# Expert tiles taken alternately from the first and the second half, so that each weight slot follows one half

## What was changed

Step 2a now works on tile a of the first half, step 2a + 1 on tile a of the second half. The table `order` holds the tile number of each step. The tables of tokens and experts are built by comparing with it. In the first expert layer the result of a step is stored to the rows of its tile, so the order of the rows in DRAM is what it was. In the second the rows are added at their tokens' places, by tables that follow from the same comparison.

```diff
+        order, order_b = k.sb(f"{name}_order", [1, tiles]), k.sb(f"{name}_order_b", [P, tiles], BF16)
...
-                    sp.dma_start(ys[bass.ds((i - 1) * (2 * P) + s * P, P), :], yb[:, s, :]).then_inc(s_st[s], 16)
+                    sp.dma_start(ys[bass.ds((i - 1) * P + s * (tiles // 2 * P), P), :], yb[:, s, :]).then_inc(s_st[s], 16)
...
-                        t = tiles - 2 + s
-                        sp.wait_ge(s_yb, t + 3)
-                        sp.dma_start(ys[t * P:(t + 1) * P, :], yb[:, s, :]).then_inc(s_st[s], 16)
+                        at = (s + 1) * tiles // 2 * P
+                        sp.wait_ge(s_yb, tiles + 1 + s)
+                        sp.dma_start(ys[at - P:at, :], yb[:, s, :]).then_inc(s_st[s], 16)
...
+                for s in range(2):
+                    half = slice(s * tiles // 2, (s + 1) * tiles // 2)
+                    v.tensor_copy(order[:, :].rearrange("p (a s) -> p a s", s=2)[:, :, s], c.iota[0:1, half])
+                    last = v.tensor_copy(order_b[:, :].rearrange("p (a s) -> p a s", s=2)[:, :, s], c.iota_b[:, half.start + 1:half.stop + 1])
+                st.link(last)
...
-                    v.tensor_tensor(tile_hit[:, q, :, :], bc(c.iota_b[:, 1:tiles + 1].unsqueeze(1), hits),
+                    v.tensor_tensor(tile_hit[:, q, :, :], bc(order_b[:, :].unsqueeze(1), hits),
...
-                st.link(v.tensor_tensor(done[:, :, :], bc(c.iota[0:1, 0:tiles].unsqueeze(2), [1, tiles, ne]),
+                st.link(v.tensor_tensor(done[:, :, :], bc(order[:, :].unsqueeze(2), [1, tiles, ne]),
```

## The computation

```python
# layer 0: 16 experts, hidden 512, relu; layer 1: 8 experts, hidden 1024, gelu; 3125 tokens of 256
topk_vals, topk_idx = jax.lax.top_k(gate_logits, 2)
topk_w = jax.nn.softmax(topk_vals, axis=-1)
h = relu(einsum('bsh,ehf->bsef', x, w1) + b1)
expert_out = einsum('bsef,efh->bseh', h, w2) + b2
sel = take_along_axis(expert_out, topk_idx[:, :, :, None], axis=2)
moe = sum(topk_w[..., None] * sel, axis=2)
```

## Baseline

| | |
|---|---|
| median time of 3 runs | 3221.86 us (3220.52 to 3225.44) |
| the profiled execution | 3217.36 us, span 3215.6 us |
| TensorE matmul busy in the span | 2350.0 us (73%) |
| VectorE, ScalarE, GpSimd busy | 53%, 45%, 62% |
| first expert layer, weight products | 1143.2 to about 1447 us |
| second expert layer, weight products | 2771.6 to 3193.9 us |

### One profiled run, no edit

One profiled execution on the slowest core, in us unless ns is written; L12 is line 12 of the kernel. 1 busy time (PEld: TensorE's weight loads), 2 busy tenths in 40 slices (PEclk: granted clock), 3 DMA queues, 4 the chain that ended last, 5 costly groups with the idle time before them and its releaser, 6 DMA issues. The chain is left out here.

```text
span 3215.6 us, 47717 instructions
## 1 busy us (share of the span) xinstructions
PE 2350.0 (73%) x11533; PEld 1764.9 (55%) x11533; DVE 1709.3 (53%) x4536; ACT 1456.0 (45%) x3766; POOL 1981.9 (62%) x1949
## 2 busy tenths in 40 slices
PE   1549999989996378870266666666666676599997
PEld 1226666767785377760144444444344445599996
DVE  6659898757786410006555566666566565411110
ACT  0246776655663223323544444444444434355553
POOL 1647777567776776646477777777777770133332
PEclk9979999999997589995576667666777667799998
DMA  6657777578887666673577777777777761563233
GB/s 215 227 162 223 221 229 208 173 232 262 253 258 223 221 209 201 190 232 105 174 211 200 204 204 204 202 205 204 201 206 209 203 170 59 172 182 89 49 76 65
DMA packets 366312, 605.79 MB, mean 188 GB/s; under 512 B 82338, under 2 KB 235179, under 8 KB 363280
## 3 DMA queue, kind: packets, MB, share of 16 engines
q0 software_dynamic: 100528, 266.63, 31.6%
q1 hardware_dynamic: 247008, 313.90, 30.5%
q10 hardware_dynamic: 18544, 22.59, 2.1%
HBM read 443.45 MB, written 164.32 MB: 189 GB/s over the span
## 5 line engine op out<-in xcount | busy, mean ns | idle before, releaser
L659 POOL DMA_INDIRECT agg_r_rows<-h_table,parts_and_x x832 | 837.6, 1007 | 290.2 <-issue 212.4
L715 PE MATMUL agg_r_sums<-agg_r_rows,agg_r_onehot 128*128 128x257 f32 x1664 | 685.4, 560 | 371.9 <-DVE agg_r_rows L697 329.9
L715 PEld LDWEIGHTS agg_r_sums<-agg_r_rows,agg_r_onehot 128*128 128x128 f32 x1664 | 417.4, 275 | 623.1 <-issue 548.0
L626 ACT ACTIVATE agg_r_gap<-iota,parts_and_x 128x128 f32<-128x128 f32 x832 | 286.8, 392 | 472.1 <-PE agg_r_sums L715 445.5
L697 DVE TENSOR_TENSOR agg_r_rows<-agg_r_rows,agg_r_rel 128x514 f32<-128x514 f32 x416 | 290.5, 698 | 297.5 <-DMA agg_r_rows<-h_table,parts_and_x 296.3
L688 DVE TENSOR_TENSOR acc<-acc,agg_r_sums 128x257 f32 (+1 forms) x836 | 353.7, 423 | 138.7 <-issue 57.9
L1555 POOL DMA_INDIRECT rl_buf<-r_table,kinds x288 | 320.5, 1113 | 136.0 <-issue 76.4
L1955 PE MATMUL f_pH<-f_xT,f_w 128*128 128x128 f32 x2816 | 352.4, 283 | 24.6 <-DMA f_w<-in_L_ffn_w 15.7
L1955 PEld LDWEIGHTS f_pH<-f_xT,f_w 128*128 128x128 f32 x2816 | 338.5, 197 | 55.1 <-issue 16.4
L1974 PE MATMUL f_pY<-f_w,f_hT 128*128 128x256 f32 x1408 | 329.0, 384 | 19.6 <-DMA f_w<-in_L_ffn_w 19.4
L2040 ACT ACTIVATE f_hT<-f_pH,f_b 128x128 f32<-128x128 f32 x704 | 198.3, 373 | 301.5 <-PE f_pH L1955 301.2
(11 more groups left out here) (404 smaller groups left out, 3502.6 us busy)
## 6 DMA issues: line engine op xcount, KB each, us to landing
agg_r_rel<-relation_rows SPq DMA_DIRECT2D x404, 260.0 KB, 3.2
relation_rows<-rl_buf SPq DMA_DIRECT2D x144, 260.0 KB, 3.4
relation_rows<-rm_buf SPq DMA_DIRECT2D x140, 260.0 KB, 3.2
relation_rows<-f_rr_buf POOLq DMA_DIRECT2D x64, 260.0 KB, 2.8
f_w<-in_L_ffn_W SPq DMA_DIRECT2D x28, 512.0 KB, 5.8
f_w<-in_L_ffn_W SPq DMA_DIRECT2D x14, 1024.0 KB, 5.6
agg_r_rows<-h_table,parts_and_x POOLq DMA_INDIRECT x832, 3.5
f_w<-in_L_ffn_w SPq DMA_DIRECT2D x38, 256.0 KB, 4.3
```

The source lines that it names most:

```text
L626: last = nc.scalar.activation(gap[:, n % HOT, t, :], c.iota[:, 0:P], ACT.Abs, bias=c.tab["b_near"][:, bass.ds(g * 2 + t, 1)])
L659: pool.indirect_dma_start(rows[:, n % SLOTS, t, :], None, table, bass.IndirectOffsetOnAxis(ap=indices[:, t:t + 1], axis=0)).then_inc(s_row ...
L715: last = nc.tensor.matmul(sums[:, (2 * n + t) % BANKS, 0:used], onehot[:, n % HOT, t, :], rows[:, n % SLOTS, t, 0:used], start=True, stop= ...
```

## Measured

The kernel needs nearly the same time, 0.41% less.

The changed kernel took 3210.01 us (median of 7 runs, 3204.38 to 3212.71) beside 3221.86 us for the kernel before. The ratio is 0.9959, 95% interval 0.9948 to 0.9971: 11.9 us less, faster by 0.41%. Its profiled execution took 3209.41 us, with a span of 3207.6 us (3215.6 us before). That pair differs by 8.0 us and not by 11.9, since single executions of one kernel lie up to 8.3 us (changed) and 11.5 us (before) apart.

A forecast was written before the change was run, and what follows sets the result against it. The prediction took TensorE as the bound in the second expert layer (0 us gained) and its 35.1 us of weight waits as on the path in the first. Terms -13, -11 and +2 summed to -22 us: 3200 us, range 3191 to 3213.

The forecast's parts named there:

- its two large terms: First expert layer: seven slot loads fewer, 13 us less, and half the waits of the remaining 12 loads gone, 11 us less.
- The second layer gives nothing: Second expert layer: TensorE is the bound, so fewer weight loads free DMA time but no time on the path, 0 us.
- The gain is waits for weights in the first layer, and all of these waits lie on the path: First expert layer: TensorE waits 35.1 us for weights, all on the path, since everything else there follows the tiles.
- Seven loads fewer take away 13 us: First expert layer: 12 slot loads instead of 19, from an estimated 11 experts in use, at 1.85 us of waiting each.
- The price of a load: First expert layer: 35.1 us of TensorE's waits for weights over 19 slot loads, 1.85 us of waiting for each.
- The remaining loads mostly come alone, get twice the room, and half of their waits go, 11 us: First expert layer: the remaining 12 slot loads, 22 us of waits, mostly come unpaired with about twice the room, saving 11 us.
- The added VectorE work and crowding at GpSimd, 2 us back: Small extra VectorE operations beside a matmul that VectorE waits for, plus a little GpSimd crowding, cost 2 us.
- The way to a slower time: Loads pair up at neighbouring steps, waits stay 35 us, late gathers add some 7 us: 3229 us; chance of slower 0.03.

## Looking back

### Why the forecast held in its range, and which of its terms missed

**The main cause.** In the first expert layer of both kernels SyncE sets the pace. For each tile it reads a table four times, takes two branches, stores a result and, where the expert changes, issues three weight transfers. It waits for nobody (one wait of 0.2 us from 1165 to 1425 us before, none from 1158 to 1436 us after). A round without a load takes it 4.2 us, where TensorE needs 3.8 to 3.9 us, and a slot load (one slot filled with one expert's weights) takes it 1.9 us more. The new order makes 15 slot loads in that layer instead of 19: 4 x 1.9 = 7.6 us by that estimate, 8.7 us measured on the layer's stretch, of which 7.2 us show as fewer waits of TensorE for weights (35.1 before, 27.9 after). With all reloads of that layer left out, the new order and the old took the same time within the intervals (ratios to the kernel before of 0.988 [0.986, 0.99] and 0.9884 [0.9865, 0.9902]). A tile without a load takes as long in both orders (4.23 and 4.27 us), so the order acts through the reloads. With two of SyncE's four table reads left out for each tile without a load, the changed kernel took 3189.06 us (0.9888 of the kernel before, some 23 us less than with all four), with the same number of loads. With two more reads for each tile it took 3277.89 us.

**The forecast was 3200 us, 22 us less than before; 3210 us came, 11.9 less.** The sum was nearly twice the gain, and its two large terms missed on the same side. The time fell into the range because the range reached up to 3213 us, and not because the terms held.

**The second layer gives nothing: right.** The prediction counted 0 there, since TensorE was busy throughout. The new order in that layer alone gave a ratio of 0.9992 [0.9981, 1.0002], with 9 slot loads instead of 14.

**The gain is waits for weights in the first layer, and all of these waits lie on the path: the first half right, the second not.** The stretch of that layer shortened by 8.7 us in the trace, of which 7.2 us are these waits. About 3 us of the medians' 11.9 us are not placed by the pair of traces; single executions scatter by more. But the path runs through SyncE. When all reloads were left out in the old order, 35.1 us of waits for weights went and 9.9 us of waits for SyncE came in their place.

**Seven loads fewer take away 13 us: wrong in size.** The step guessed 11 experts in use from the 19 loads. They could also come from more experts with a single tile each, and did: 15 loads in the new order, one more than the experts in use, so 14 experts, of which only 5 had two or more tiles (14 + 5 = 19). (One more, since an expert is cut by the middle: the old order makes no load near its middle tile, none from 1267.5 to 1316.5 us.) Where an expert has one tile, the old order loads it once as well, and the new order saves nothing. Four loads fewer at 1.85 us give 7.4 us; the waits fell by 7.2. The price of a load held, but for another reason than the one given: it is close to the 1.9 us that SyncE spends on a load.

**The remaining loads mostly come alone, get twice the room, and half of their waits go, 11 us: this step failed.** The 15 loads left wait 27.9 us, 1.86 us each, against 1.85 us before: nothing went. Few of them came alone: of the 13 reloads two came right at the start, six at every other step from 1286 us on and four at neighbouring steps from 1366 us on. And room did not help the one that did. The step took the landing of paired loads as what is waited for, but landing was not the limit (median 4.3 us for a half before and after). SyncE falls behind while it has nothing to load, and reaches the first load after a quiet stretch just when TensorE runs dry. One such load came alone, 6.5 us after its slot was free, and TensorE waited 4.05 us for it, longer than for any load in the old order (3.4 us). The two loads that follow a quiet stretch hold 8.4 of the 27.9 us. With fewer reads they cost 0.4 us, the waits fell to 14.2 us in all, and there the new order was worth 17.1 us of the stretch (292.5 against 275.4 us) instead of 8.7. There SyncE has time to spare in tiles without a load (it waits 14.3 us for TensorE's second product from 1165 to 1270 us), so spread loads find it free, while a round with loads at neighbouring steps still takes it 6.1 us. With one more read in each of a tile's two weight steps the waits put down to the weights' DMA rose to 47.0 us, with the same loads.

**The added VectorE work and crowding at GpSimd, 2 us back: right in that they are small.** GpSimd's busy time in the stretch is 189 us in every kernel, and no new wait for gathered rows appeared (12.7 us before, 12.4 us after, once, at the start). The first product started 1.0 us later in the trace of the changed kernel; a single pair of traces doesn't tell that from scatter.

**The way to a slower time did not come.** It needed loads that pair up and gathers that come late. The four loads at neighbouring steps from 1366 us on cost what such loads cost before, about 2 us each; the gathers were not late.

**What the prediction left out: the clock.** The same 1662 matmuls were busy for 264.33 us before, 262.62 after, and 253.57 us with fewer reads. In the changed kernel TensorE stood still for 4.34 us before the product at 1290.01 us. Here are the windows of a quiet stretch and of the one behind that wait (window, length, busy us of PE, PEld, DVE, ACT and POOL with instructions, granted PE clock, DMA share, GB/s):

```profile
1207.00:1215.00 8.00, 7.62 (x52) 6.62 (x51) 0.85 (x2) 2.80 (x12) 6.44 (x8) 1.00 0.59 186
...
1289.90:1294.00 4.10, 3.99 (x19) 4.02 (x20) 0.00 (x0) 0.10 (x1) 0.00 (x0) 0.50 0.42 149
```

The granted clock is 1.00 in the first and 0.50 in the second, 2.4 and 1.2 GHz, and the 16 matmuls behind the wait took 3.75 us, not 2.02:

```profile
1290.01 3.75 PE L1956 MATMUL f_pH<-f_xT,f_w 128*128 128x128 f32 x16 [4.34 <-DMA f_w<-in_L_ffn_w]
```

The Trainium skill, "TensorE: Matmul & The Clock Gate", section "What's actually happening", describes the two states, 1.2 and 2.4 GHz, set by how busy TensorE has been; the trace agrees, with 0.50 and 1.00. From the changed kernel to the one with fewer reads the stretch lost 24.5 us: 13.7 of waits for weights, 2.4 of waits for SyncE and 9.1 of matmul time, less 0.7 of other waits that rose. That the slower products lengthened the layer is not shown by this: SyncE went on without a pause beside them, and time that TensorE loses while SyncE is behind comes off its next wait.

### What to carry to other kernels

Before giving a transfer more room, compare the moment of its issue with the moment its buffer came free: a gap there (6.5 us here) is the issuing engine's lateness, and better spread transfers do not cure it. Then ask for the issuing engine's own waits: if it has none, it sets the pace, whatever the waits of the others are put down to. And when estimating how often a rare event comes from a count alone, work out both ends of what the count allows (here 10 to 16 experts in use, 16 being all there are) and not the convenient one.

### What the runs showed of the hardware that was not expected

- A table read on SyncE, with its register work and check, takes about 0.6 us from one to the next, of which the load itself is 0.27 us. Rows of the changed kernel from 1170 to 1208 us, nine to ten tiles, one line of the kernel each (duration min/median/max in ns, first and last start):

```profile
L1880 SPq FUSED_REGOPS  x18: 47/106/155, 1172.0 to 1206.1; - x18
L1880 SPq TENSOR_LOAD <-f_etab x9: 263/272/544, 1172.1 to 1205.8; - x9
L1880 SPq SEQ_ASSERT  x9: 18/18/18, 1172.6 to 1206.3; - x9
...
L1881 SPq TENSOR_LOAD <-f_etab x9: 266/271/353, 1172.7 to 1206.5; - x9
```

  The loads of lines 1880 and 1881 start 0.6 us apart (1172.1 and 1172.7).
- Two such reads more for each tile cost 1.06 us a tile, in a kernel where TensorE is busy for nearly nine tenths of the stretch; two fewer in each tile without a load gave 24.5 us over 64 tiles.
- A wait of 4.34 us was followed by 4.1 us at a granted clock of 0.50 (1.2 GHz) and by 16 products at nearly twice their length (3.75 us, not 2.02).
- In the kernel before SyncE waited once, for 0.2 us, from 1165 to 1425 us, so it set the pace; yet nearly all waits of TensorE in that layer were put down to the weights' DMA, 35.1 us beside 1.8 us for SyncE.
